# A cross-attention and mixture-of-experts kernel: the matmuls that spread the experts' weights, and those of the second bias, with operands of 128 rows

**Trace summary.** How to read it: one execution, slowest core, us unless ns; L and a number is a source line. 1 busy time by engine, 2 the same in 40 slices (tenths; PEclk the granted TensorE clock), 3 DMA queues, 4 the chain that set the end, 5 groups by cost and what they waited for, 6 DMA issues and landing times.

```text
span 308.9 us, 6268 instructions
## 1 busy us (share of the span) xinstructions
PE 286.0 (93%) x2522; PEld 209.0 (68%) x2522; DVE 233.5 (76%) x374; ACT 157.2 (51%) x224; POOL 176.5 (57%) x99
## 2 busy tenths in 40 slices
PE   5768988989999899999999999979899999989995
PEld 5657666756767587676768767657686587757773
DVE  5876969999897957499695759995886767863533
ACT  2655464464655353652554255243627362857762
POOL 2307997656556463756556375355554573867772
PEclk9999999999999999999999999999999999999999
DMA  7970000000003000000000000000000000000101
GB/s 212 346 223 1 2 0 2 3 0 2 2 0 120 18 3 0 3 11 0 2 3 0 2 0 2 2 0 2 1 2 2 0 0 0 4 0 0 36 0 34
DMA packets 7500, 8.05 MB, mean 26 GB/s; under 512 B 912, under 2 KB 6432, under 8 KB 7216
## 3 DMA queue, kind: packets, MB, share of 16 engines
q1 hardware_dynamic: 7472, 7.66, 8.0%
HBM read 7.13 MB, written 0.52 MB: 25 GB/s over the span
## 4 chain that ended last, share of the span: by engine, by line
PE 49%; DVE 22%; issue 12%; POOL 5%; ACT 5%; SPq 5%; DMA 1%; POOLq 0%; DVEq 0%; ACTq 0%
PE ps L433 11%; PE ps L446 9%; PE ps L379 6%; PE ps L381 4%; PE ps L380 4%; DVE e_buf L934 4%; PE ps L481 4%; DVE rope_s L921 3%; DVE k_rot L915 3%; ACT e_buf L730 3%; PE ps L460 2%; DVE cT_all L882 2%; SPq L357 2%; PE ps L637 2%; DVE recip L938 2%
## 5 line engine op out<-in xcount | busy, mean ns | idle before, releaser
L1199 POOL TENSOR_TENSOR half_sum<-e_buf 128x1024 f32<-128x1024 f32 x32 | 79.8, 2495 | 94.8 <-DVE e_buf L934 94.7
L730 ACT ACTIVATE e_buf<-ps 128x1024 f32<-128x1024 f32 x64 | 62.1, 1022 | 85.7 <-PE ps L433 85.7
L934 DVE TENSOR_SCALAR e_buf<-e_buf 128x1024 f32<-128x1024 f32 x64 | 49.0, 781 | 35.8 <-ACT e_buf L730 35.6
L433 PE MATMUL ps<-q_sb,k_rot 32*128 32x256 f32 x1024 | 64.3, 387 | 2.7 <-ACT e_buf L730 2.7
L446 PE MATMUL ps<-e_buf,v_sb 128*64 128x256 f32 x512 | 62.1, 385 | 0.0
L433 PEld LDWEIGHTS ps<-q_sb,k_rot 32*128 32x128 f32 x1024 | 49.3, 184 | 14.3 <-issue 7.8
L1247 POOL TENSOR_TENSOR w_split<-e_buf,w_split 128x512 fp32r<-128x512 f32 x31 | 40.0, 1298 | 17.1 <-ACT w_split L833 13.5
L446 PEld LDWEIGHTS ps<-e_buf,v_sb 128*64 128x64 f32 x512 | 34.0, 136 | 20.5 <-issue 3.8
L1204 POOL TENSOR_TENSOR key_sum<-half_sum 128x1024 f32<-128x1024 f32 x16 | 38.1, 2379 | 1.3
L1134 DVE TENSOR_TENSOR e_buf<-e_buf,ps 128x512 f32<-128x512 f32 x32 | 21.4, 684 | 18.0 <-ACT e_buf L827 15.3
L827 ACT ACTIVATE e_buf<-ps,b_sb 128x512 f32<-128x512 f32 x32 | 22.0, 687 | 12.6 <-PE ps L381 12.6
(11 more groups left out here) (118 smaller groups left out, 485.1 us busy)
## 6 DMA issues: line engine op xcount, KB each, us to landing
w_ffn_raw<-w_t SPq DMA_DIRECT2D x2, 1024.0 KB, 5.3
cT_all<-ctx_in SPq DMA_DIRECT2D x1, 768.0 KB, 8.4
e_buf<-wk SPq DMA_DIRECT2D x1, 512.0 KB, 4.3
e_buf<-wq SPq DMA_DIRECT2D x1, 512.0 KB, 5.2
e_buf<-wv SPq DMA_DIRECT2D x1, 512.0 KB, 6.4
o_sb<-consts SPq DMA_DIRECT2D x1, 512.0 KB
wo_sb<-wo SPq DMA_DIRECT2D x1, 512.0 KB
x_all<-x SPq DMA_DIRECT2D x1, 384.0 KB, 9.2
```

What stands on the lines that cost most here:

```text
L433: ins = mm(bank(h)[:, (kt % 2) * NQ:(kt % 2 + 1) * NQ], k_rot[rows, n % 2, half, kt * P:(kt + 1) * P], q_sb[rows, n % 2, half, :], start=( ...
L730: nc.scalar.activation(e_at(n, r)[:, 2 * i:2 * i + 2, :, :].rearrange("p h k q -> p (h k q)"), flat(ps[i][:, :, :]), ACT.Exp, scale=SCALE) ...
L934: v.tensor_scalar(e, e, E_MIN, E_MAX, ALU.max, ALU.min).then_inc(clip_done, 1)
L1199: nc.gpsimd.tensor_tensor(half_sum[:, r, :, :], e[:, :, 0, :], e[:, :, 1, :], ALU.add).then_inc(half_done, 1)
```

**Timings so far.**

- time, median of 3 runs (lowest to highest): 311.63 us (311.12 to 312.17)
- the profiled execution: its time, its span: 310.69 us, 308.9 us
- busy in the span: TensorE matmuls, weight loads: 286.0 us (93%), 209.0 us (68%)
- busy in the span: VectorE, ScalarE, GpSimd: 233.5 us (76%), 157.2 us (51%), 176.5 us (57%)
- spread of the weights (L607), 16 rows in, 512 columns: 16 matmuls, mean 494 ns
- second bias (L633 and L634): 4 matmuls, mean 390 ns
- up, second and third matmul of a tile (L380, L381), 128 rows, 512 columns: 64 matmuls, mean 392 ns
- cast of 128x512 on ScalarE (L833): 32, mean 614 ns

**Computes.**

```python
x = x + cross_attention(layer_norm(layer_norm(x)), layer_norm(ctx))   # 16 heads of 64, rope on the keys, scores clipped to +-11
h = layer_norm(x)                                # 1024 tokens x 128
logits = h @ router_w.T                          # 8 experts
combine = softmax of the two largest logits, scattered to their experts, 0 elsewhere   # 1024 x 8
hmid = gelu(h @ w1[e].T + b1[e])                 # 8 experts, 256 wide each
y[e] = hmid @ w2[e].T + b2[e]
out = x + sum over e of y[e] * combine[:, e]
```

**Change tried.** The operands of the spreading matmuls (`sel_exp`, `combT`) and of the second bias (`b2_hi`, `b2_lo`) are taken over all 128 partitions; the rows behind the first 16 hold zeros. The zeros of `sel_exp` come with the transfer of the constants, which moves 128 rows now. Those of `b2` come from a memset on VectorE at the start, which the transfers of the small constants wait for. Those of `combT` come from a copy on ScalarE in unit 12 of attention, whose contents in the first 16 rows are written over later.

```diff
@@ -130,6 +130,7 @@
 W_HI_UNIT = (4, 5, 7, 8)
 ROUTE_UNIT = (11, 12, 13, 14)
 SPLIT_UNIT = (2, 4, 8)
+CLEAR_UNIT = 12
 
 
 def build(nc, x, ctx_in, cos_t, sin_t, vecs, wk, wq, wv, wo, bo, router_t, w1_t, b1_t, w2_t, b2, consts, out):
@@ -171,7 +172,7 @@
         vec_sb = sb("vec_sb", [P, 4])
         b1_sb = sb("b1_sb", [P, FT])
         router_sb = sb("router_sb", [P, E])
-        b2_sb = sb("b2_sb", [2 * E, D])
+        b2_sb = sb("b2_sb", [P, D])
         ident = sb("ident", [P, P])
         sel_sum_minus = sb("sel_sum_minus", [P, G * 32 + 1])
         sel_sum = sel_sum_minus[:, 0:G * 32].rearrange("p (g m) -> p g m", m=32)
@@ -217,17 +218,18 @@
         def query_order_raw(w):
             return w.rearrange("p (g i a) -> p g a i", g=G, a=2)
 
-        exp_raw = flat(cT_all[0:2 * E, 0:2, :])
+        exp_raw = flat(cT_all[:, 0:2, :])
         h_norm = cT_all[:, 2, :].rearrange("p (t d) -> p t d", d=D)
         hT = flat(xT_all[:])
         hT_hi = w_split[:, WK_HI:WK_HI + TOK]
         hT_lo = w_split[:, WK_LO:WK_LO + TOK]
         mid_hi = w_split[:, WQ_HI:WQ_HI + BUF * CH].rearrange("p (n t) -> p n t", t=CH)
         mid_lo = w_split[:, WV_HI:WV_HI + BUF * CH].rearrange("p (n t) -> p n t", t=CH)
-        combT = flat(c_parts[0:2 * E, 0, :, :])
-        sel_exp = flat(c_parts[0:2 * E, 1, :, :])
-        b2_hi = x_parts[0:2 * E, 0, 0, 0:D]
-        b2_lo = x_parts[0:2 * E, 0, 1, 0:D]
+
+        combT = flat(c_parts[:, 0, :, :])
+        sel_exp = flat(c_parts[:, 1, :, :])
+        b2_hi = x_parts[:, 0, 0, 0:D]
+        b2_lo = x_parts[:, 0, 1, 0:D]
         act_out = e_buf[:, 0, 0:BUF * CH].rearrange("p (n t) -> p n t", t=CH)
         mid = e_buf[:, 0, BUF * CH:2 * BUF * CH].rearrange("p (n t) -> p n t", t=CH)
         yT = rope_s[:, 0, :]
@@ -314,6 +316,7 @@
         comb_done = sem("comb_done")
         combT_filled = sem("combT_filled")
         combT_done = sem("combT_done")
+        combT_zero = sem("combT_zero")
         b2_done = sem("b2_done")
         w12_hi_done = sem("w12_hi_done")
         w12_lo_done = sem("w12_lo_done")
@@ -353,6 +356,8 @@
                 (iota[:].rearrange("p t e -> p (t e)"), consts[:, C_IOTA:C_IOTA + TT * E]),
                 (b1_sb[:], b1_t), (router_sb[:], router_t), (b2_sb[0:E, :], b2), (b2_sb[E:2 * E, :], b2),
             ]
+
+            sp.wait_ge(zeros_done, 1)
             for dst, src in rest:
                 sp.dma_start(dst, src).then_inc(in_rest, 16)
             assert len(rest) == REST
@@ -362,7 +367,7 @@
 
             sp.wait_ge(split_done, B)
             sp.wait_ge(c_hi_done, B)
-            sp.dma_start(exp_raw, consts[0:2 * E, C_EXP:C_EXP + E * P]).then_inc(in_exp, 16)
+            sp.dma_start(exp_raw, consts[:, C_EXP:C_EXP + E * P]).then_inc(in_exp, 16)
             for i, (t0, t1) in enumerate(PIECES):
                 sp.wait_ge(final_done, i + 1)
                 at = t0 % (CH // P)
@@ -747,19 +752,28 @@
                     copy(hT_hi[:, cols], hT[:, cols]).then_inc(hT_hi_done, 1)
                 if part == 2:
                     act.wait_ge(combT_filled, r + 1)
+                    if r == 0:
+                        act.wait_ge(combT_zero, 1)
                     w = (t1 - t0) * P
-                    copy(combT[:, cols], bank(ROUTE_B[r])[0:2 * E, 0:w]).then_inc(combT_done, 1)
+                    copy(combT[0:2 * E, cols], bank(ROUTE_B[r])[0:2 * E, 0:w]).then_inc(combT_done, 1)
 
             def w12_hi(i):
                 act.wait_ge(in_up if i < 2 else in_down, 16)
                 at = (W1_HI, W1_HI + HW, W2_HI, W2_HI + HW)[i]
                 copy(w_ffn[:, at:at + HW], w_ffn_raw[:, (i % 2) * HW:(i % 2 + 1) * HW]).then_inc(w12_hi_done, 1)
+
+            def combT_clear():
+                act.wait_ge(in_exp, 16)
+                act.wait_ge(v_filled, 2 * (B - 1) * G)
+                copy(combT, exp_raw).then_inc(combT_zero, 1)
 
             def slot(n):
                 b, s = divmod(n, G)
                 more = n + 1 < UNITS
                 exps(n, 0, 0)
                 exps(n, 0, 1)
+                if n == CLEAR_UNIT:
+                    combT_clear()
                 if n in W_HI_UNIT:
                     w12_hi(W_HI_UNIT.index(n))
                 if n in SPLIT_UNIT:
@@ -1093,6 +1107,7 @@
                     route(0, "weigh")
 
             chain.link(v.memset(recip[:], 0.0))
+            chain.link(v.memset(b2_sb[:], 0.0))
             v.tensor_copy(recip_hi[:], recip[:]).then_inc(zeros_done, 1)
             dve.wait_ge(in_ctx0, 16)
             norm_stats([c_rows[:, t, :] for t in range(KT)], 0).then_inc(var_done, 1)
```

**Estimate beforehand.** The prediction took TensorE to bound the feed-forward stage. Its terms, 3.1 us for the second half plus 1.6 for the first minus 0.3 for the clearing copy, gave 4.4 us, so 307.3 us, between 305.5 and 309.6.

**After the run.** Run time went down by 1.4%.

| | before | after |
|---|---|---|
| time, median (lowest to highest) | 311.90 us (311.12 to 312.17), 4 runs | 307.52 us (306.56 to 308.27), 4 runs |
| ratio after / before, 95% interval | | 0.9862 [0.9821, 0.9903] |
| the profiled execution: its time, its span | 310.69 us, 308.9 us | 308.25 us, 306.5 us |

The kernel is faster by 311.90 - 307.52 = 4.4 us. One thing has to be known for the numbers: of every kernel here some executions have a mean granted clock of 0.993 or less and take 1.4 to 2.2 us longer than those at 0.997 or more, so that a median depends on how many of each there are, and between executions at 0.997 or more the gain is 4.2 us (306.56 and 306.79 us, against a median of 310.85 us for twelve such executions of before).

What follows compares the result with a forecast made beforehand.

Steps and rivals of the forecast that it cites:

- The first step: Feed-forward stage, TensorE: 128 rows on both operands restore the even step, 0.39 us less at each of 16 places, at most 6.2 us.
- The second bias: Feed-forward stage: counted as one place together with the spread before it, within the 16 places of 0.39 us each.
- The term for the second chunk: Eight places in the second half of the feed-forward stage, where TensorE hardly waits: counted whole, 3.1 us gained.
- The term for the first chunk: Eight places in the first half of the feed-forward stage, some running towards an existing wait: counted half, 1.6 us gained.
- The wait that was named: TensorE idle 1.0 us from 272 us, part of it until the second chunk's weights come; VectorE's routing won't shrink as much.
- The term for the clearing copy: ScalarE, unit 12: a copy of 1024 columns takes about 1.1 us, TensorE at times waiting on exponentials, 0.3 us lost.
- The small memset and the larger transfer: A memset at the start and a transfer long before its use: about nothing lost.
- The rival that was named: Row count not the cause, nothing returns, clearing copy delays exponentials by its whole length: 312.7 us; chance of slower 0.05.

**Why the prediction was right.**

The forecast was 307.3 us, the measured time is 307.52 us. The main cause: a matmul of 16 rows among matmuls of 128 rows broke TensorE's even step, and TensorE's stream set the time of most of the feed-forward stage. Around such a spread of the experts' weights three steps from start to start took 1.08 us instead of 0.69; with 128 rows, the last 112 of them zeros, they take 0.68 us. Taken back alone, with all the preparation left in, the row count gave the old time: 312.12 us, 1.0013 [0.9991, 1.0035] of the kernel before.

The first step, that each of 16 places gives back 0.39 us once it has 128 rows, held as a mechanism. It is the change between 128 rows and 16 or 64 that costs, not the matmul: with 64 rows the kernel took 311.10 us with the starts of 16 rows, and with each 16-row spread issued twice the second one added 0.23 us, as much as any other matmul. What the traces show of the break is that a weight load right behind a change of the row count starts together with its own matmul (at 260.83 and 261.26 us in the trace of before), and the others around it 0.22 or 0.23 us ahead of theirs. The Trainium skill says under TensorEngine Tiling (Array Packing), Tiling Modes, Key Properties, that a change of the tiling mode, other than one of the tile alone, drains TensorE; the 0.39 us for a visit to 16 or 64 rows agree with it, while neither the drain nor the mode is seen in a trace. The second bias, two matmuls of 16 rows right behind a spread, added nothing of its own, as was forecast: in the trace of before the starts from the up matmul ahead of that spread (245.34 us) to the second down matmul behind the bias (246.90) span 1.56 us, 0.41 more than five even steps of 0.23.

The term for the second chunk, eight spreads counted whole at 3.1 us, measured 3.2 us in the trace: against before, its first up matmul starts 0.75 us later and its last down matmul 2.45 us earlier.

The term for the first chunk, half of eight spreads or 1.6 us, was too large: it brought 1.0 us, all of it ahead of the output projection of the last batch. The wait that was named, for the second chunk's weights, was the right one: together with an earlier wait in the same routing it took all that the four spreads behind the projection gave. So half of the eight would have been right, had the four ahead of it given 0.39 us each. From the residual of the last batch on, the second chunk's routing is a chain on VectorE; from the start of the residual to that of the last step of the weights it lasts 272.54 - 256.19 = 16.35 us before and 273.29 - 256.91 = 16.38 us after, and TensorE must wait for its end. Before, then after:

```profile
256.19 0.42 DVE L956 TENSOR_TENSOR x_all<-ps,x_all 128x256 f32<-128x256 f32 x1 [3.81 <-PE ps L481]
...
272.54 0.19 DVE L1015 TENSOR_TENSOR comb<-one,comb 128x32 f32<-128x32 f32 x1
```

```profile
256.91 0.42 DVE L970 TENSOR_TENSOR x_all<-ps,x_all 128x256 f32<-128x256 f32 x1 [3.08 <-PE ps L486]
...
273.29 0.19 DVE L1029 TENSOR_TENSOR comb<-one,comb 128x32 f32<-128x32 f32 x1
```

TensorE's earlier arrival turned into waits: 1.3 us instead of 0.4 for the weights, and 0.6 us for the normalised rows. With 16 rows put back in just these four spreads the kernel took 308.12 us, no more than the change itself within the intervals, and by its trace it lost nothing. With 16 rows put back in the second chunk it took 310.33 us, and only 1.3 us of the gain was left.

The four spreads ahead of the projection gave 1.0 us instead of 4 x 0.39 = 1.6, which the forecast had no reason for. In the trace the first two gave 0.19 us each. Their other neighbours have another shape still: behind the second stand matmuls with 32 output columns, the first of which starts 0.32 us behind the spread in the trace of after, and ahead of the first stand some with 64. That this is the reason is argued, not tested. The third gave 0.43 and the fourth 0.40 us, but between these two 0.25 us was lost again, to all appearance to VectorE. The matmuls that spread the reciprocals of the softmax sums start 0.41 us behind the one ahead of them, and 0.23 us before the change. Their operand `recip_parts` was finished 0.30 us ahead of the weight load that reads it (246.83, 247.13), and is now finished at 248.28, 0.12 us ahead of it (before, then after):

```profile
246.35 0.48 DVE L942 SCALAR_TENSOR_TENSOR recip_parts<-recip_hi,sel_sum_minus,recip 128x256 fp32r<-128x256 f32 x1
247.13 0.90 PEld L474 LDWEIGHTS ps<-recip_parts,sel_head 128*128 128x128 f32 x6
```

```profile
247.79 0.49 DVE L956 SCALAR_TENSOR_TENSOR recip_parts<-recip_hi,sel_sum_minus,recip 128x256 fp32r<-128x256 f32 x1
248.40 0.78 PEld L479 LDWEIGHTS ps<-recip_parts,sel_head 128*128 128x128 f32 x6 [0.41 <-issue]
```

The profile names no releaser there; that TensorE waited for VectorE is read from these times.

The term for the clearing copy, 0.3 us lost, measured nothing. On ScalarE's timeline it is there, as long as was estimated (1.05 us against about 1.1):

```profile
186.36 1.05 ACT L768 CAST c_parts<-cT_all 128x1024 fp32r<-128x1024 f32 x1
189.94 1.03 ACT L735 ACTIVATE e_buf<-ps 128x1024 f32<-128x1024 f32 x1 [2.53 <-PE ps L438]
```

But it stands where ScalarE had time: behind it ScalarE waited another 2.53 us for TensorE before the next exponential. Between 22.4 and 241 us TensorE's work shifted by 0.01 us beyond what the clock took. The small memset and the larger transfer cost nothing that could be measured either: with all of the preparation in and 16 rows the kernel took 1.0013 of the time before, as said.

The sum was 4.4 us; by the traces, with the clock's dip set apart, it is 1.0 + 0 + 3.2 = 4.2 us. The two errors, 0.6 us too much for the first chunk and 0.3 us for a loss that didn't come, nearly cancel, so the sum came out closer than its terms by luck. That the medians differ by 4.4 us, too, hangs on which executions had the dip; executions without it differ by 4.2 us. The rival that was named, that the row count isn't the cause, nothing returns and the copy holds up the exponentials by its whole length (312.7 us), failed in both halves.

**What to carry to other kernels.**

Where TensorE bounds a stage, look at the distance of starts around every matmul whose operands have another number of rows than its neighbours'; if it isn't the even step, rows of zeros up to the neighbours' number can be nearly free: a matmul of 128 rows took no longer here than a 16-row one behind another (0.23 us a step either way).
If such matmuls must stay small, put them one behind the other, so that the break is paid once for all of them.
Before adding up the gain, find the next wait in each stretch: here a chain of 16.4 us on another engine swallowed what four of the 16 breaks would have given back.

**What the runs showed of the hardware.**

A spread of 64 rows gave the same break as one of 16 rows, 1.08 us for three steps, so an operand with half of the 128 rows cost the whole of it.

TensorE's granted clock fell in some executions and not in others at the same place of the same kernel: from 22 to 26 us it was 0.57 of full speed in the profiled execution of the change and 1.00 in that of before, both after TensorE had stood idle for about 2.7 us, waiting for the first exponentials. A block of scores took 3.69 us instead of 2.01 there, 1.7 us in all. Four of the eight kernels' profiled executions show such a fall, all from about 22 to 26 us. An earlier start of the warm-up matmuls, 1.50 instead of 1.76 us, with the memset moved behind it, didn't remove it: three of six executions took 306.5 to 307.0 us and three 308.1 to 308.4 us. What decides it was not found.
